# Transformer tower on one core: gate products and query/key splits of the first batch on VectorE, and two bank pairs for the last transposed tiles

## The chip, the cores and the metric

The kernel runs on one core of one Trainium2 chip. A core has five engines with instruction streams of their own: TensorE (PE), VectorE (DVE), ScalarE (ACT), GpSimd (POOL) and SyncE (SP, which only issues DMAs here). They meet by semaphores. PE writes its results to PSUM, whose banks hold 512 float32 values per partition; DVE and ACT read them there, POOL does not touch PSUM in this kernel. The metric is the device time of one execution in microseconds, as the median of several runs.

## The reference

The input is 16 batches of 1024 token numbers. Each batch goes through three parts, all in float32, and every value is compared with this computation:

```
h = table[ids] @ W_e2h + b
for i in range(6):                        # convolutions of width 3 along the tokens
    a, g = split(conv1d(h, conv_w[i]) + conv_b[i])
    h = (a * sigmoid(g) + h) * 0.7071
h = h @ W_h2e + b
x = layernorm(h)
q1, k1, q2, k2, v = x @ Wq1, x @ Wk1, x @ Wq2, x @ Wk2, x @ Wv      # 8 heads of 16
attn1, attn2 = softmax(q1 k1 / 4), softmax(q2 k2 / 4)
alpha = gate(mean, std, max, min of attn1 and attn2 over windows of 4 rows)
h = h + (alpha * attn1 + (1 - alpha) * attn2) @ v @ Wo
h = h + ffn(layernorm(h))                 # layernorm, one expert with gelu, a last matmul with gelu
```

## The kernel before

**Loop and steps.** A loop goes over the batches. In each batch 16 units (two kinds of attention times eight heads) have 8 tiles of 128 rows each, so there are `STEPS` = 128 steps. A step on PE is `scores` (queries against keys, 128 x 1024 values into `ps_s`), `weighted` (exponentials times v, into `ps_o`) and `scores_t` (the transposed tile, keys against queries, into `ps_t`). DVE takes the row maxima out of `ps_s` and the minima, ACT sums the squares and, with `exp_t`, takes the exponential of the transposed tile out of `ps_t` into one of four slots of `exps`. The transposed tile lags 12 steps (`LAG_T`) behind the scores, the weighted sum 14 (`LAG_V`). Into the gaps of the steps a plan sets the side tasks: the rest of the batch before (gate, output projection, feed-forward, `POST`) and the preparation of the batch after (`PRE`: gather, six convolution layers, layer norm, projections).

**Preparation.** The first batch has nobody to be prepared beside, so before the loop every engine walks through `PRE` alone (`for tk in PRE: task("pre", 0, tk)`). A layer has four chunks of 256 tokens. PE computes `conva` and `convg` of a chunk (three matmuls each); ACT copies the first half to `va` and takes tanh of the gate half into `ug`; the gate product, four instructions on POOL, writes the next layer's input `xc`: (ug + 1) / 2, times `va`, plus the old `xc`, times 0.7071. A layer's chunk c waits for the products c + 1 of the layer before. `va` and `ug` have two buffers, so `conva` on ACT waits for the product two chunks earlier. After the layers come `h2e` (out of `xc`, with the bias added on DVE into `h_next`), `ln1`, the transposes `xnT`, four `qk` tasks (query and key, two halves each) and `v`. A `qk` task is a matmul, ACT's copy to `stage`, and the split on POOL into three bfloat16 parts: cast, subtract, cast, subtract. SP waits for the second split to load the first unit's queries (`load_q(0)`) and for the fourth to load its keys (`load_k(0)`); the first `scores` of the loop wait for both.

**Tail.** After the loop the last 12 transposed tiles and 14 weighted sums are left. PE issues `scores_t` and `weighted` in turn, ACT the exponentials. Tile 4 is the first of the last unit: it also waits for the row of maxima, `mrow`, which POOL splits, DVE transposes and SP stores with four DMAs. DVE collects `ps_o` after weighted sums 5 and 13 (`unit`); then the last batch's `POST` follows as a chain.

**Order.** Side tasks are counted per engine: `ENGINES` lists for each kind of task which engines take part, `Side.upto` counts an engine's tasks up to a given one, and `wait_side` waits for that count. `wait_own` lets a task wait for the engine's own task before, and `chain` lets an instruction wait for the one before it in a task. In the preparation and the tail the side tasks go round three banks (`ps_w` and the two of `ps_t`), in the loop they have `ps_w` alone.

Of the kernel before, what the change touches and what calls it, by code (L numbers as in the profile page):

```python
# [20 lines left out]
ALU = mybir.AluOpType  # L21
ACT = mybir.ActivationFunctionType
AX = mybir.AxisListType.X

P = 128
# [6 lines left out]
STEPS = U * T  # L32
# [21 lines left out]
def two(kind):  # L54
# [18 lines left out]
    "ln1": ("dve", "pool"), "xnT": ("pe", "act"), "qk": ("pe", "act", "pool"), "v": ("pe", "dve"),  # L73
}
READER = {k: ("dve" if "dve" in v else "act") for k, v in ENGINES.items() if "pe" in v and len(v) > 1}

# [71 lines left out]


class Side:  # L150

# [4 lines left out]
    def upto(self, phase, i, eng, task):  # L156
        tasks = PHASES[phase]
        n = 0 if task is None else tasks.index(task) + 1
        count = sum(eng in ENGINES[t[0]] for t in tasks[:n])
        if phase == "pre":  # L160
            return count
        count += sum(eng in ENGINES[t[0]] for t in PRE)
        return i * sum(eng in ENGINES[t[0]] for t in BODY) + count


def tower_kernel(nc, ids, table, consts, w_e2h, b_e2h, conv_w, conv_b, w_h2e, b_h2e, wq1, wk1, wq2, wk2, wv, wo,
# [4 lines left out]
    with ExitStack() as ctx:  # L171
# [108 lines left out]
        def bank_of(phase, task):  # L280
# [5 lines left out]
            return (ps_w[:, :], ps_t[:, 0, :], ps_t[:, 1, :])[users.index(task) % 3]  # L286

        def wait_bank(eng, phase, i, task):

            task = ("fc2", 1) if task[0] == "fc2p" else task  # L290
            users = [t for t in PHASES[phase] if t[0] in READER]
            at = users.index(task) - (1 if phase == "body" else 3)
            if at >= 0:
                wait_side(eng, phase, i, READER[users[at][0]], users[at])
            elif phase != "pre":
                wait_side(eng, phase, i, "act")
                wait_side(eng, phase, i, "dve")

        def wait_own(eng, phase, i, name, task):

            tasks = PHASES[phase]
            before = [t for t in tasks[:tasks.index(task)] if name in ENGINES[t[0]]]
            if before or phase != "pre":
                wait_side(eng, phase, i, name, before[-1] if before else None)
# [18 lines left out]
        def _(sp):  # L323
# [44 lines left out]
            for dst, src in weight_loads:  # L368
                sp.dma_start(dst, src).then_inc(s_load, 16)
            wait_side(sp, "pre", 0, "pool", QK[0][1])  # L370
            load_q(0)
            wait_side(sp, "pre", 0, "pool", QK[0][3])
            load_k(0)
# [29 lines left out]
        def _(pe):  # L403
# [13 lines left out]

            def scores_t(i, n):

                m = (n - LAG_T) % STEPS  # L420
                u, t = m // T, m % T
                if t == 0:
                    pe.wait_ge(s_mrow, i * (U * 64) + 64 * (n // T + 2))
                pe.wait_ge(s_exp, i * STEPS + n + 1)
                for c in range(2):
                    last = mm(ps_t[:, c, :], kst[:, u % RING, P * t:P * t + P],
                              qst[:, u % RING, 512 * c:512 * c + 512])
                last.then_inc(s_st, 1)
# [28 lines left out]
            def task(phase, i, tk):  # L457
# [76 lines left out]
                elif kind in ("conva", "convg"):  # L534
                    _, l, c = tk
                    if l == 0:
                        w("act", ("e2h", min((CH * c + CH) // 512, 1)))
                    else:
                        w("pool", ("convg", l - 1, min(c + 1, NC - 1)))
                    g = kind == "convg"  # L540
# [3 lines left out]
                elif kind == "h2e":  # L544
                    w("pool", ("convg", LAYERS - 1, NC // 2 * (tk[1] + 1) - 1))
                    for q in range(4):
# [34 lines left out]
            for n in range(LAG_V):  # L581
                if n < LAG_T:
                    scores_t(NB, n)
                weighted(NB, n, phase="tail")
# [5 lines left out]
        def _(act):  # L590
# [11 lines left out]

            def exp_t(i, n):
                act.wait_ge(s_pv, i * STEPS + n + 1)
                act.wait_ge(s_st, i * STEPS + n + 1)
                nc.scalar.activation(exps[:, n % RING, :], ps_t[:, :, :].rearrange("p c q -> p (c q)"), ACT.Exp,  # L606
                                     scale=0.5).then_inc(s_exp, 1)
# [7 lines left out]
            def task(phase, i, tk):  # L615
# [57 lines left out]
                elif kind in ("conva", "convg"):  # L673
                    _, l, c = tk
                    k = CONV.index(tk) // 2
                    if kind == "conva" and k >= 2:
                        w("pool", CONV[2 * (k - 2) + 1])
                    if kind == "conva":
# [6 lines left out]
                elif kind == "qk":  # L685
                    _, a, which, k = tk
                    at = QK[a].index(tk)
                    if at >= 2:
                        w("pool", QK[a][at - 2])
                    elif phase == "body":  # L690
                        w("pool", None)
# [15 lines left out]
            for tk in PRE:  # L707
                task("pre", 0, tk)
            with act.Fori(0, NB // E) as group:
                for e in range(E):  # L710
# [9 lines left out]
            for n in range(LAG_T):  # L720
                exp_t(NB, n)
            for tk in TAIL:
# [4 lines left out]
        def _(dve):  # L727
# [34 lines left out]
            def moments(i, src, k, tiles=range(T)):  # L762
# [6 lines left out]
                return last  # L769

            def task(phase, i, tk):
                kind = tk[0]
                if "dve" not in ENGINES[kind]:
                    return
# [101 lines left out]
        def _(pool):  # L876
# [37 lines left out]
            def task(phase, i, tk):  # L914
                kind = tk[0]
                w = lambda of, t: wait_side(pool, phase, i, of, t)
                if kind == "gather":
# [8 lines left out]
                    return  # L926
                if "pool" not in ENGINES[kind]:
                    return
# [114 lines left out]
            for tk in PRE[1:]:  # L1043
                task("pre", 0, tk)
            per = 0
            for tk in BODY:
# [63 lines left out]
```

## Time and profile before

| | |
|---|---|
| median of three runs | 5753.43 us (5746.42 to 5753.47) |
| profiled execution | 5751.02 us, its span 5749.1 us |
| busy in the span | PE 5173.5, ACT 5228.8, DVE 5052.4, POOL 2419.3 us |
| mean granted clock of PE | 0.965 |

The busy times are sums over the whole span, nearly all of it the loop, in which PE, ACT and DVE are each busy for some nine tenths. They say nothing of the preparation and the tail, which are read from their own stretches of the timeline. A busy matmul is not one at full rate: the granted clock stands beside it, 1.00 for 2.4 GHz and 0.50 for 1.2 GHz.

### The profile page before, as it was taken

The numbers are of one execution on the slowest core, as the hardware profiler recorded it, in microseconds if no ns is written. First come the engines' busy times: TensorE is split into PE (matmuls) and PEld (weight loads), VectorE is DVE, ScalarE is ACT, GpSimd is POOL, SyncE is SP. The second block draws the span as 40 slices with busy tenths as digits, with TensorE's granted clock in tenths as the row PEclk, the third lists the DMA queues.
The fourth block names the chain that finished last, engine by engine and source line by source line (L and its number), as shares of the span: only waits on it lengthen the run. The fifth ranks groups of instructions, "written<-read, shape, count | busy, mean of one in ns | idle before, by whom it ended". The sixth has DMA issues, their size and how long they took to land.

```text
span 5749.1 us, 118743 instructions
## 1 busy us (share of the span) xinstructions
PE 5173.5 (90%) x33798; PEld 2439.7 (42%) x33798; DVE 5052.4 (88%) x7409; ACT 5228.8 (91%) x7937; POOL 2419.3 (42%) x4456
## 2 busy tenths in 40 slices
PE   6999989989898998989889898998989899898996
PEld 4443434344353443435344353443434344343442
DVE  2989899998999999899998999999898998989982
ACT  2999999999999999999989999999999999999994
POOL 6525344252533525344352543525354352533523
PEclk8999999999999999999999999999999999999997
DMA  1111111111111111111111111111121111212110
GB/s 40 19 21 32 18 32 21 22 28 19 31 21 32 19 20 32 18 32 21 23 28 21 32 18 32 20 19 32 19 34 18 25 26 20 32 21 29 21 22 13
DMA packets 140246, 140.63 MB, mean 24 GB/s; under 512 B 64524, under 2 KB 83596, under 8 KB 139468
## 3 DMA queue, kind: packets, MB, share of 16 engines
q1 hardware_dynamic: 134428, 123.99, 15.5%
q0 software_dynamic: 4352, 8.92, 0.7%
q8 instruction: 289, 4.73, 0.3%
q14 instruction: 361, 2.96, 0.2%
q10 hardware_dynamic: 816, 0.02, 0.0%
HBM read 21.26 MB, written 8.91 MB: 5 GB/s over the span
## 4 chain that ended last, share of the span: by engine, by line
PE 42%; ACT 21%; issue 18%; DVE 11%; POOL 7%; ACTq 1%; DVEq 0%; POOLq 0%; DMA 0%; SPq 0%
PE ps_w L405 18%; PE ps_t L405 10%; ACT junk L599 9%; PE ps_o L405 8%; ACT exps L606 7%; PE ps_s L405 6%; DVE neg_s L744 5%; DVE rowmin L752 2%; ACT hpre L610 2%; DVE bn L764 1%; ACT chan L610 1%; ACT stage L610 1%; POOL part L890 1%; POOL odif L978 1%; POOL o L978 0%
## 5 line engine op out<-in xcount | busy, mean ns | idle before, releaser
L744 DVE TENSOR_SCALAR_CACHE_REDUCE neg_s<-ps_s 128x1024 f32<-128x1024 f32 x2048 | 2490.4, 1216 | 407.6 <-PE ps_s L405 329.9
L752 DVE TENSOR_REDUCE rowmin<-neg_s 128x1 f32<-128x1024 f32 x2049 | 2479.1, 1210 | 0.0
L599 ACT ACTIVATE junk<-neg_s,negmax 128x1024 bf16<-128x1024 f32 x2048 | 2354.6, 1150 | 78.9 <-DVE neg_s L744 72.7
L606 ACT ACTIVATE exps<-ps_t 128x1024 f32<-128x1024 f32 x2060 | 2112.2, 1025 | 145.7 <-PE ps_t L405 139.0
L405 PE MATMUL ps_o<-exps,v_cur 128*32 128x256 f32 x16512 | 1355.1, 401 | 199.3 <-DVE o_raw L760 164.6
L405 PE MATMUL ps_t<-qst,kst 99*128 99x512 bf16 x4120 | 1276.4, 392 | 212.0 <-ACT exps L606 208.9
L405 PE MATMUL ps_s<-kst,qst 96*128 96x512 bf16 x4096 | 1246.8, 386 | 18.3 <-DMA kst<-part 14.4
L405 PE MATMUL ps_w<-xc,cw 128*128 128x256 f32 x4704 | 1166.8, 384 | 4.4 <-DVE h L800 3.4
L405 PEld LDWEIGHTS ps_w<-xc,cw 128*128 128x128 f32 x4704 | 898.0, 192 | 225.9 <-DVE h L800 11.3
L405 PEld LDWEIGHTS ps_o<-exps,v_cur 128*32 128x32 f32 x16512 | 329.7, 109 | 1108.6 <-issue 629.7
L890 POOL TENSOR_SCALAR ctmp<-ug 128x256 f32<-128x256 f32 x408 | 164.6, 404 | 1470.1 <-ACT ug L681 1451.3
L405 PEld LDWEIGHTS ps_t<-qst,kst 99*128 99x128 bf16 x4120 | 236.3, 97 | 1124.6 <-issue 592.3
L405 PEld LDWEIGHTS ps_s<-kst,qst 96*128 96x128 bf16 x4096 | 397.7, 99 | 449.2 <-issue 173.2
L599 ACT ACTIVATION_READ_ACCUMULATOR junk<-neg_s,negmax 128x1 f32 x2048 | 408.1, 199 | 0.0
L890 POOL TENSOR_SCALAR mparts<-negmax 128x8 bf16<-128x8 f32 x256 | 51.4, 201 | 745.0 <-DVE neg_s L744 704.4
L1013 POOL TENSOR_TENSOR ctmp<-ctmp,va 128x256 f32<-128x256 f32 x408 | 297.4, 729 | 34.1
L1014 POOL TENSOR_TENSOR ctmp<-ctmp,xc 128x256 f32<-128x256 f32 x408 | 278.7, 683 | 32.0
L681 ACT ACTIVATE ug<-ps_w,cb_half 128x256 f32<-128x256 f32 x392 | 187.1, 477 | 80.9 <-PE ps_w L405 80.8
L610 ACT ACTIVATE va<-ps_w,cb 128x256 f32<-128x256 f32 x392 | 186.0, 474 | 66.9 <-PE ps_w L405 51.7
L405 PE MATMUL ps_w<-hpre,fc2s 128*128 128x512 f32 x264 | 156.4, 715 | 62.5 <-ACT hpre L661 62.5
L890 POOL TENSOR_SCALAR xc<-ctmp 128x256 f32<-128x256 f32 x408 | 166.4, 408 | 66.5 <-POOL ctmp L1014 66.5
L744 DVE DVE_READ_ACCUMULATOR neg_s<-ps_s 128x1 f32 x2048 | 169.8, 83 | 0.0
(183 smaller groups left out, 3871.2 us busy)
## 6 DMA issues: line engine op xcount, KB each, us to landing
qst<-part SPq DMA_DIRECT2D x257, 96.0 KB, 2.7
kst<-part SPq DMA_DIRECT2D x257, 96.0 KB, 2.9
qst<-part SPq DMA_DIRECT2D x257, 64.0 KB, 2.8
kst<-part SPq DMA_DIRECT2D x257, 64.0 KB, 2.8
qst<-mrow SPq DMA_DIRECT2D x1028, 1.5 KB
out_dram<-z SPq DMA_DIRECT2D x17, 512.0 KB, 3.2
qst<-part SPq DMA_DIRECT2D x257, 32.0 KB, 2.4
kst<-part SPq DMA_DIRECT2D x257, 32.0 KB, 2.5
```

The lines of the kernel that those rows point to most:

```text
L405: return nc.tensor.matmul(dst, lhs, rhs, start=start, stop=stop, **kw)
L599: nc.scalar.activation(junk[:, n % 2, :], neg_s[:, n % SLOTS_S, :], ACT.Exp, scale=-1.0, bias=negmax[:, r, t:t + 1], accum_out=sumsq[:, r, ...
L606: nc.scalar.activation(exps[:, n % RING, :], ps_t[:, :, :].rearrange("p c q -> p (c q)"), ACT.Exp, scale=0.5).then_inc(s_exp, 1)
L610: return nc.scalar.activation(dst, src, ACT.Identity, **kw)
L681: last = nc.scalar.activation(ug[:, c % 2, :], bank[:, CH:2 * CH], ACT.Tanh, scale=0.5, bias=cb_half[:, 2 * l + 1:2 * l + 2])
L744: nc.vector.tensor_scalar(neg_s[:, n % SLOTS_S, :], ps_s[:, n % 2, :], -1.0, None, ALU.mult, ALU.min, accum_out=negmax[:, r, t:t + 1]).the ...
L752: nc.vector.tensor_reduce(rowmin[:, r, t:t + 1], neg_s[:, m % SLOTS_S, :], axis=AX, op=ALU.max, negate=True).then_inc(s_min, 1)
L764: last = nc.vector.bn_stats(bn[:, t, :], src[:, t, :])
L890: return nc.gpsimd.tensor_scalar(*args)
L978: last = tt(dst[:, :, :].rearrange("p t (h d) -> p h t d", h=H), o_units[:, H * a:H * a + H, :, 0:HD], of(recip, a).unsqueeze(3).to_broadc ...
L1013: chain(i, tt(ctmp[:, 1, :], ctmp[:, 0, :], va[:, c % 2, :], ALU.mult))
L1014: chain(i, tt(ctmp[:, 2, :], ctmp[:, 1, :], x_in, ALU.add))
```

## The change

In the preparation, and only there, the gate products and the query/key splits are done by DVE. A table `FIRST` names the engines of the two kinds of task there, and a function `engines(phase, kind)` replaces the look-ups in `ENGINES` for that phase. Every wait for these tasks names DVE instead of POOL, and ACT and POOL each wait for all of DVE's preparation before they enter the loop. DVE's new instructions do the same arithmetic in the same order. In the tail, the odd transposed tiles go to the first two banks of `ps_s`, which the loop's scores no longer use. Tile n there waits for the exponential two tiles back instead of one, and for the loop's last row maximum.

```diff
+FIRST = {"convg": ("pe", "act", "dve"), "qk": ("pe", "act", "dve")}
...
+def engines(phase, kind):
+
+    return FIRST.get(kind, ENGINES[kind]) if phase == "pre" else ENGINES[kind]
...
+        def bank_t(phase, n):
+
+            if phase == "tail" and n % 2:
+                return ps_s[:, 0, :].rearrange("p (c q) -> p c q", c=2)
+            return ps_t[:, :, :]
...
-            wait_side(sp, "pre", 0, "pool", QK[0][1])
+            wait_side(sp, "pre", 0, "dve", QK[0][1])
             load_q(0)
-            wait_side(sp, "pre", 0, "pool", QK[0][3])
+            wait_side(sp, "pre", 0, "dve", QK[0][3])
             load_k(0)
...
-                pe.wait_ge(s_exp, i * STEPS + n + 1)
+                if phase == "tail" and n:
+                    pe.wait_ge(s_max, i * STEPS + 2)
+                    pe.wait_ge(s_exp, i * STEPS + n)
+                else:
+                    pe.wait_ge(s_exp, i * STEPS + n + 1)
+                bank = bank_t(phase, n)
                 for c in range(2):
-                    last = mm(ps_t[:, c, :], kst[:, u % RING, P * t:P * t + P],
+                    last = mm(bank[:, c, :], kst[:, u % RING, P * t:P * t + P],
                               qst[:, u % RING, 512 * c:512 * c + 512])
...
-                        w("pool", ("convg", l - 1, min(c + 1, NC - 1)))
+                        w(FIRST["convg"][2] if phase == "pre" else "pool", ("convg", l - 1, min(c + 1, NC - 1)))
...
+            wait_side(act, "body", 0, "dve")
             with act.Fori(0, NB // E) as group:
...
+            def first(tk):
+
+                wait_side(dve, "pre", 0, "act", tk)
+                if tk[0] == "convg":
+                    _, l, c = tk
+                    x_in = xc[:, l % 2, 1 + CH * c:1 + CH * c + CH]
+                    x_out = xc[:, (l + 1) % 2, 1 + CH * c:1 + CH * c + CH]
+
+                    chain(0, nc.vector.tensor_scalar(ctmp[:, 0, :], ug[:, c % 2, :], 1.0, 0.5, ALU.add, ALU.mult))
+                    chain(0, nc.vector.tensor_tensor(ctmp[:, 1, :], ctmp[:, 0, :], va[:, c % 2, :], ALU.mult))
+                    chain(0, nc.vector.tensor_tensor(ctmp[:, 2, :], ctmp[:, 1, :], x_in, ALU.add))
+                    return nc.vector.tensor_scalar(x_out, ctmp[:, 2, :], RES, 1.0, ALU.mult, ALU.mult)
+                _, a, which, k = tk
+                dst = part[:, a, which, :, 512 * k:512 * k + 512]
+                chain(0, nc.vector.tensor_copy(dst[:, 0, :], stage[:, k, :]))
+                chain(0, nc.vector.tensor_tensor(srest, stage[:, k, :], dst[:, 0, :], ALU.subtract))
+                chain(0, nc.vector.tensor_copy(dst[:, 1, :], srest))
+                return nc.vector.tensor_tensor(dst[:, 2, :], srest, dst[:, 1, :], ALU.subtract)
...
             for tk in PRE[1:]:
                 task("pre", 0, tk)
+            wait_side(pool, "body", 0, "dve")
```

On DVE, the end of the preparation before the change: the two `h2e` additions, layer norm, the two copies of v, and then the loop.

```order
L846 MEMSET kst 3x4096 [waits s_dchain]
L814 TENSOR_TENSOR h_next<-ps_t,row 128x512 [waits side_pe,s_init,s_load]
L814 TENSOR_TENSOR h_next<-ps_t,row 128x512 [waits side_pe]
L764 BN_STATS bn<-h_next 128x6 [waits side_dve]
L764 BN_STATS bn<-h_next 128x6 x7
L768 BN_AGGR mv<-bn 128x2 [waits s_dchain]
L768 BN_AGGR mv<-bn 128x2 x7
L823 COPY v_next<-ps_w 128x32x16 [waits side_pe]
L823 COPY v_next<-ps_t 128x32x16 [waits side_pe]
```

On DVE after the change, from the last of 24 gate products on to the loop, with the first of four splits (`part` is the split's result, `stage` ACT's copy; `side_dve` is DVE's own count).

```order
L798 TENSOR_SCALAR ctmp<-ug 128x256 [waits side_act,side_dve]
L799 TENSOR_TENSOR ctmp<-ctmp,va 128x256 [waits s_dchain]
L800 TENSOR_TENSOR ctmp<-ctmp,xc 128x256 [waits s_dchain]
L801 TENSOR_SCALAR xc<-ctmp 128x256 [waits s_dchain]
L856 TENSOR_TENSOR h_next<-ps_t,row 128x512 [waits side_pe] x2
L783 BN_STATS bn<-h_next 128x6 [waits side_dve]
...
L804 CAST part<-stage 128x512 [waits side_act,side_dve]
L805 TENSOR_TENSOR ctmp<-stage,part 128x512 [waits s_dchain]
L806 CAST part<-ctmp 128x512 [waits s_dchain]
L807 TENSOR_TENSOR part<-ctmp,part 128x512 [waits s_dchain]
...
L865 COPY v_next<-ps_w 128x32x16 [waits side_pe]
```

The 24 products stand ahead of both additions into `h_next`, and the four splits ahead of the copies of v; POOL keeps only the four instructions of layer norm there.

On PE, the tail before the change, from the last unit's first tile (the one with `s_mrow`) backwards by two tiles: every transposed tile writes `ps_t`.

```order
L405 MATMUL ps_t<-qst,kst 128x512 [waits s_exp]
L405 MATMUL ps_t<-qst,kst 128x512
L405 MATMUL ps_o<-exps,v_cur 32x256 [waits s_exp]
L405 MATMUL ps_o<-exps,v_cur 32x256 x3
L405 MATMUL ps_t<-qst,kst 128x512 [waits s_exp,s_mrow]
```

The same place after the change.

```order
L417 MATMUL ps_s<-qst,kst 128x512 [waits s_exp,s_max]
L417 MATMUL ps_s<-qst,kst 128x512
L417 MATMUL ps_o<-exps,v_cur 32x256 [waits s_exp]
L417 MATMUL ps_o<-exps,v_cur 32x256 x3
L417 MATMUL ps_t<-qst,kst 128x512 [waits s_exp,s_max,s_mrow]
L417 MATMUL ps_t<-qst,kst 128x512
L417 MATMUL ps_o<-exps,v_cur 32x256 [waits s_exp]
L417 MATMUL ps_o<-exps,v_cur 32x256 x3
L417 MATMUL ps_s<-qst,kst 128x512 [waits s_exp,s_max]
```

The order of the work is the same; the tiles alternate between `ps_s` and `ps_t`, and tile 4 keeps its wait for the row of maxima.

## Rows read from the trace of the kernel before

**Rows 1.** Stretches: length, busy time (count) by engine, clock, DMA share, GB/s
```profile
26.80:95.50 68.70, 64.23 (x297) 54.94 (x297) 0.69 (x1) 22.49 (x49) 53.15 (x96) 0.99 0.00 1
95.50:131.70 36.20, 11.00 (x40) 7.33 (x40) 4.36 (x19) 3.58 (x6) 19.82 (x20) 0.59 0.10 12
...
5636.50:5664.80 28.30, 25.37 (x136) 4.74 (x136) 2.87 (x6) 14.90 (x16) 1.53 (x8) 0.52 0.01 1
```

**Rows 2.** Timeline of the convolutions: start, length, engine, line, instruction [idle before]
```profile
33.18 1.27 PEld L405 LDWEIGHTS ps_w<-xc,cw 128*128 128x128 f32 x6
...
37.07 1.27 PEld L405 LDWEIGHTS ps_w<-xc,cw 128*128 128x128 f32 x6
...
90.05 0.40 POOL L890 TENSOR_SCALAR ctmp<-ug 128x256 f32<-128x256 f32 x1 [0.18 <-POOL xc L890]
90.33 0.47 ACT L681 ACTIVATE ug<-ps_w,cb_half 128x256 f32<-128x256 f32 x1
...
92.81 0.40 POOL L890 TENSOR_SCALAR ctmp<-ug 128x256 f32<-128x256 f32 x1 [0.18 <-POOL xc L890]
...
95.53 2.05 PE L405 MATMUL ps_t<-wh2e,xc 128*128 128x128 f32 x8 [4.39 <-POOL xc L890]
```

**Rows 3.** DVE by line, 85 to 132 us: busy us, mean ns, idle before
```profile
L814 DVE TENSOR_TENSOR h_next<-ps_t,row 128x512 f32<-128x512 f32 x2 | 1.4, 692 | 77.8 <-PE ps_t L405 77.8
L823 DVE COPY v_next<-ps_w 128x512 f32<-128x512 f32 x1 | 0.7, 692 | 14.0 <-PE ps_w L405 14.0
...
L768 DVE BATCH_NORM_AGGREGATE mv<-bn 128x2 f32<-128x6 f32 x8 | 0.6, 153 | 0.1
```

**Rows 4.** DVE by line, whole span
```profile
L793 DVE COPY winm<-ps_w 64x256 f32<-64x256 f32 x17 | 7.1, 416 | 21.5 <-PE ps_w L405 21.5
```

**Rows 5.** Timeline of DVE at the start
```profile
15.67 3.47 DVE L846 MEMSET kst<- 3x4096 bf16 x1 [0.91 <-DVE xc L842]
```

**Rows 6.** Timeline of the splits and the loop's entry
```profile
111.62 0.62 POOL L890 TENSOR_SCALAR part<-stage 128x512 bf16<-128x512 f32 x1 [4.84 <-ACT stage L610]
...
127.95 1.84 SPq L343 DMA_DIRECT2D kst<-part  x3
...
131.78 1.03 PE L405 MATMUL ps_s<-kst,qst 96*128 96x512 bf16 x2 [14.39 <-DMA kst<-part]
```

**Rows 7.** Timeline of the tail: tiles 4, 10 and 11 on PE, collection on DVE
```profile
5645.51 1.01 PE L405 MATMUL ps_t<-qst,kst 99*128 99x512 bf16 x2 [0.25 <-ACT exps L606]
...
5658.74 1.04 PE L405 MATMUL ps_t<-qst,kst 99*128 99x512 bf16 x2 [0.16 <-ACT exps L606]
...
5659.71 1.08 PE L405 MATMUL ps_o<-exps,v_cur 128*32 128x256 f32 x8
5659.88 1.02 ACT L606 ACTIVATE exps<-ps_t 128x1024 f32<-128x1024 f32 x1 [1.19 <-PE ps_t L405]
...
5660.95 1.03 PE L405 MATMUL ps_t<-qst,kst 99*128 99x512 bf16 x2 [0.16 <-ACT exps L606]
...
5664.85 0.45 DVE L760 STREAM_TRANSPOSE o_raw<-ps_o 128x256 f32<-128x256 f32 x1 [14.52 <-PE ps_o L405]
```

**Rows 8.** Maxima's DMAs: issues in the timeline; GB/s in 40 slices, 5642 to 5644
```profile
5639.00 3.06 SPq L350 DMA_DIRECT2D qst<-mrow  x4
...
GB/s 14 0 0 0 0 0 0 0 0 0 0 0 0 1 20 9 0 0 0 0 0 0 0 0 0 0 0 0 0 0 0 0 0 0 0 0 0 0 0 0
```

**Rows 9.** Stretches of the loop, first and last batch, as rows 1
```profile
135.00:137.00 2.00, 2.00 (x14) 0.47 (x12) 1.69 (x5) 2.00 (x4) 1.39 (x3) 0.89 0.14 34
...
5591.00:5600.00 9.00, 8.97 (x44) 2.11 (x44) 7.98 (x10) 7.40 (x11) 7.82 (x10) 0.50 0.04 14
5600.00:5602.00 2.00, 2.00 (x20) 0.94 (x16) 1.80 (x4) 1.90 (x3) 0.08 (x1) 0.96 0.67 206
```

**Rows 10.** Two batches of the loop, as rows 1
```profile
2238.88:2584.75 345.87, 317.06 (x2072) 147.15 (x2070) 314.13 (x460) 322.71 (x490) 143.95 (x268) 0.97 0.17 24
3962.13:4303.40 341.27, 310.89 (x2072) 145.12 (x2070) 313.72 (x460) 322.58 (x490) 143.99 (x268) 0.98 0.17 25
```

More of the change, by code:

```diff
@@ L158, in upto @@
         n = 0 if task is None else tasks.index(task) + 1
-        count = sum(eng in ENGINES[t[0]] for t in tasks[:n])
+        count = sum(eng in engines(phase, t[0]) for t in tasks[:n])
         if phase == "pre":
             return count
-        count += sum(eng in ENGINES[t[0]] for t in PRE)
+        count += sum(eng in engines("pre", t[0]) for t in PRE)
         return i * sum(eng in ENGINES[t[0]] for t in BODY) + count
@@ L301, in wait_own @@
             tasks = PHASES[phase]
-            before = [t for t in tasks[:tasks.index(task)] if name in ENGINES[t[0]]]
+            before = [t for t in tasks[:tasks.index(task)] if name in engines(phase, t[0])]
             if before or phase != "pre":
@@ L416, in scores, with scores_t @@
                 last.then_inc(s_scores, 1)
-            def scores_t(i, n):
+            def scores_t(i, n, phase="body"):
                 m = (n - LAG_T) % STEPS
@@ L544, in task @@
                 elif kind == "h2e":
-                    w("pool", ("convg", LAYERS - 1, NC // 2 * (tk[1] + 1) - 1))
+                    w(FIRST["convg"][2] if phase == "pre" else "pool",
+                      ("convg", LAYERS - 1, NC // 2 * (tk[1] + 1) - 1))
                     for q in range(4):
@@ L582, in _ @@
                 if n < LAG_T:
-                    scores_t(NB, n)
+                    scores_t(NB, n, phase="tail")
                 weighted(NB, n, phase="tail")
@@ L601, in squares, with exp_t @@
                                      accum_out=sumsq[:, r, t:t + 1]).then_inc(s_sq, 1)
-            def exp_t(i, n):
+            def exp_t(i, n, phase="body"):
                 act.wait_ge(s_pv, i * STEPS + n + 1)
                 act.wait_ge(s_st, i * STEPS + n + 1)
-                nc.scalar.activation(exps[:, n % RING, :], ps_t[:, :, :].rearrange("p c q -> p (c q)"), ACT.Exp,
+                nc.scalar.activation(exps[:, n % RING, :], bank_t(phase, n).rearrange("p c q -> p (c q)"), ACT.Exp,
                                      scale=0.5).then_inc(s_exp, 1)
@@ L688, in task @@
                     if at >= 2:
[L689 removed]
+                        w(FIRST["qk"][2] if phase == "pre" else "pool", QK[a][at - 2])
                     elif phase == "body":
@@ L720, in _ @@
             for n in range(LAG_T):
-                exp_t(NB, n)
+                exp_t(NB, n, phase="tail")
             for tk in TAIL:
@@ L769, in moments @@
                 return last
+            def first(tk):
[14 more added lines that the diff above has]
+                return nc.vector.tensor_tensor(dst[:, 2, :], srest, dst[:, 1, :], ALU.subtract)
             def task(phase, i, tk):
                 kind = tk[0]
-                if "dve" not in ENGINES[kind]:
+                if "dve" not in engines(phase, kind):
+                    return
+                if phase == "pre" and kind in FIRST:
+                    wait_own(dve, phase, i, "dve", tk)
+                    first(tk).then_inc(side_sem["dve"], 1)
                     return
@@ L926, in task @@
                     return
-                if "pool" not in ENGINES[kind]:
+                if "pool" not in engines(phase, kind):
                     return
```

2 lines of the change are left out of this document (1 added, 1 removed).

## The prediction

> **What bounds the kernel now.** I read the stages first: one table of busy time for stretches before and after the loop over batches [rows 1]. The reader should see that the change acts in three. From 26.8 to 95.5 us the convolutions of the first batch run: PE is busy 64.23 of 68.7 us, POOL 53.15, DVE 0.69. From 95.5 to 131.7 us the first batch is normalised, projected and split: POOL has 19.82 us, DVE 4.36. From 5636.5 to 5664.8 us the last twelve transposed tiles run: PE 25.37, ACT 14.90 of 28.3 us. The loop between executes the same instructions before and after, so it moves as a whole when the preparation ends earlier.
>
> Then the timeline of the convolutions [rows 2]. Early, PE sets the pace: three groups of matmuls, one and a half chunks, start 37.07 - 33.18 = 3.89 us apart, so 2.59 us a chunk. Late, POOL sets it: its chunks start 92.81 - 90.05 = 2.76 us apart. The projection after the last layer starts at 95.53, when POOL's last gate product has ended.
>
> Then DVE's own rows for prices [rows 3, 4], the split stage [rows 6], and the tail [rows 7]: a transposed tile starts on PE every (5660.95 - 5645.51) / 7 = 2.21 us. In each step ACT's exponential takes 1.02 us, and PE, at 1.2 GHz, waits for it to empty the one pair of banks and then fills them again.
>
> **The gate products.** 24 chunks of four POOL instructions (96 in [rows 1]) go to DVE. The trace has no DVE instruction from SBUF to SBUF of this kind, so I bound it by the nearest rows. A 256-wide copy out of PSUM took 0.416 us [rows 4], a 512-wide copy and a 512-wide add out of PSUM 0.69 us [rows 3]: 0.35 (half of the latter) to 0.43. I take 0.43. A wait for DVE's own previous instruction cost 0.1 us where batch-norm aggregation waited [rows 3]. A chunk is then 4 x (0.43 + 0.10) = 2.1 us, under PE's 2.59, so PE hides it with 0.47 us to spare. 24 x 2.59 = 62.2 us from 26.8 is 89.0; then 0.2 us to ACT (5659.88 - 5659.71 = 0.17 from PE's going on to the exponential [rows 7]), 0.47 for the last tanh [rows 2], 2.1 for the last chunk: 91.8 instead of 95.4, where POOL's last product ended. **Gain 3.5 us** (3.2 to 4.0 at the two prices). What is late next is PE. The add of the first output half, which now stands on DVE behind the last chunk (0.69 us), lies beside the second half's matmuls.
>
> Those matmuls ran 2.05 us after PE had waited 4.39 us [rows 2], and the stretch that they open was granted 0.59, the one before 0.99 [rows 1]; at 2.4 GHz they take half. PE now waits some 1.7 us only. I take two thirds of the 1.0: **0.6 us** (0 to 1.0).
>
> **The query/key splits.** Four splits of four instructions ran on POOL from 111.62 until the loads of k were issued at 127.95: 16.3 us in a row [rows 6]. On DVE each has two 512-wide casts and two 512-wide subtractions. The subtractions I price at 0.68 (the add's 0.69, hardly less from SBUF); the casts between 0.53 (512 elements at the 1.08 ns per element between the 256- and 512-wide copies, nothing for the start) and 0.69; I take 0.59. A split is 2 x 0.59 + 2 x 0.68 + 4 x 0.10 = 2.94 us, four are 11.8. **Gain 4.5 us** (3.7 with 0.69 throughout, 7.8 with 0.53 and free waits). The stage tiles are ready in time: ACT refills one after each split, 0.6 us against a split of 2.9.
>
> The Trainium skill (VectorE: DVE Perf Modes, "The perf-mode tier table") says that float32 copies and scalar operations from SBUF to SBUF run at twice the rate of two-tensor operations. By that page a cast would be an estimated 0.41 us and the splits would gain 5.9 us, the gate products 0.3 us at the end of the last chunk; no row here shows it, and the sum does without.
>
> The two copies of v now stand on DVE behind the splits: 1.4 us. They lie beside the 131.78 - 127.95 = 3.8 us in which k lands [rows 6]; if k landed in 1.4 us they would be bare. POOL's and ACT's new waits at the loop's entry end with these copies. Behind POOL's is the gather for the next batch, which waits for SP's ids, and those are issued after k in any case. SP's two waits only change semaphore.
>
> Preparation: 3.5 + 0.6 + 4.5 = **8.6 us**.
>
> **The last twelve tiles.** With two bank pairs, tile n needs the exponential of n - 2. Tiles 0 to 3 then run ahead, but tile 4 is the first that reads the last unit's row of maxima, and keeps its wait. Those four DMAs are issued until 5639.00 + 3.06 = 5642.1; their bytes end in the slices (0.05 us each) from 5642.65 to 5642.80, so 5642.8 is the earliest [rows 8]. k's loads released PE 2.0 us after their issuing ended [rows 6], which would be 5644.1. I take 5643.5, where tile 4 began at 5645.51. So of four tiles' lead all but 2.0 us is lost to this DMA.
>
> From there PE does not stop. At 1.2 GHz it needs 0.97 us for a tile (5659.71 - 5658.74), and 5660.95 - 5659.71 - 0.16 of waiting = 1.08 from the weighted sum to the next tile [rows 7]: 2.05 us a step against 2.21. Now the clock. In the loop, after a stall, PE worked nearly without a gap on the same kinds of tiles at 0.50 for nine microseconds up to 5600, then was granted 0.96; at the loop's entry, where PE began at 131.78 [rows 6], the mean of 0.89 from 135 to 137 puts the rise near 135.4, after 3.7 us of work [rows 9]. In the tail before, with a gap in every step, it stayed low, 0.52 over the stretch [rows 1]. The gaps go, so I expect the rise between these two, after some 6 us. At 2.4 GHz a step of PE is half of 2.05, as long as ACT's 1.02; with some handing over, 1.1.
>
> Six us hold 2.9 steps, the other 4.1 take 4.5: tile 11 starts at 5654.0, and the 3.9 us from it to DVE's collection shrink to 2.5, the exponential's 1.02 and half of the rest, so that this is at 5656.5 instead of 5664.85 [rows 7]. **Gain 8.3 us** (7.0 to 9.4 for a rise after 9 or 3.7 us). ACT's exponentials only move up, and what follows is a chain of DVE, POOL and short matmuls that is the same.
>
> **Sum.** 8.6 + 8.3 = 16.9 us. The profiled execution took 5751.02 us (span 5749.1, 1.9 around it): 5734.1. The median of the three runs is 5753.43, 2.4 above the profile; they lie from 5746.42 to 5753.47.
>
> **Rivals.** *The tail stays at 1.2 GHz.* For: 25.37 busy of 28.3 us did not raise it [rows 1]. Against: nearly without gaps the loop's stretch rose [rows 9]. Seven steps of 2.05 from 5643.5 and the 3.9 us from tile 11 to the collection end at 5661.8: gain 3.1, total 11.7, 5739.3 us. The opposite, 2.4 GHz from tile 4 on, gains 11.2: 5731.2 us.
>
> *The loop gives it back.* Batches are not equal: one takes 345.87 us at a mean clock of 0.97, another 341.27 at 0.98 [rows 10]. An earlier start lets the slow stretches of the clock fall elsewhere in each batch. For: these two differ by 4.6 us, and there are 16. Against: the three runs, with the same loop, lie within 7 us. Half a microsecond more per batch is 8 us: 5742 us, no change.
>
> *DVE pays a flush at each chained instruction.* For: the one chained memset began 0.91 us after its predecessor [rows 5]. Against: the aggregation's 0.1 us [rows 3]. With 0.91 a chunk is 4 x 1.34 = 5.4 us, 24 of them 129 us instead of 68.5, the splits 24.7 instead of 16.3; less the tail's gain that is +60, 5811 us. PE is overtaken from 0.22 us per wait, the kernel becomes slower from about 0.35. The Trainium skill (VectorE: DVE Perf Modes, "The DRAIN you can't avoid") speaks for this one: the pipe empties after every operation, and eight copies of 693 ns took 13.88 us. The aggregation's row disagrees with a gap of that size.
>
> **How the numbers follow.** Forecast 0.58, tail at 1.2 GHz 0.20, tail at 2.4 GHz 0.06, loop gives it back 0.12, flush 0.04. A measurement of this kernel tells 0.2% from no change, 11.5 us, so faster is under 5741.9. The forecast lies there but for an upper tail of 0.02, the fast tail wholly, the tail at 1.2 GHz three times in four (2.6 us of margin, where the runs lie up to 3.5 from their middle): 0.56 + 0.06 + 0.15 = 0.77, and 0.01 of the rest. Slower is the flush, 0.04; no change 0.18. The forecast's own range adds the bounds of the terms and half the runs' spread: 5725 to 5740. For 8 times in 10 I go to 5722 (7.8 for the splits and the fast tail) and to 5744 (the tail at 1.2 GHz, DVE at its dear prices, a long run).
>
> **What would show it.** Right: DVE chunks near 2.1 us with PE's starts 2.59 apart to the end; the projection near 91.9; k's loads near 118.5; tile 4 of the tail near 5643.5 less the shift of 8.6, waiting for the DMA of the maxima; the clock rising some 6 us later. Wrong: DVE chunks over 2.6 us, a loop longer by more than 8 us, or a tail whose tiles stay 2.05 us apart.

## The result and the profile after

The changed kernel takes 5719.16 us (median of 5 runs, 5716.94 to 5729.13), the kernel before on the same chip 5751.40: ratio 0.9947, 95% interval 0.9936 to 0.9958. That is 32 us, where 17 were forecast, and the time lies below the forecast's range. The profiled executions, spans of 5749.1 and 5715.0 us, differ by 34.1.

The first view is the table of stretches, as in [rows 1]: first of the changed kernel, then the loop alone of the kernel before. The cuts are the same in both: the end of the gate products, the first scores, the first of the last twelve transposed tiles, DVE's last collection, the end.

```profile
core 0: us, PE busy (x) PEld busy (x) DVE busy (x) ACT busy (x) POOL busy (x), PEclk, DMA share, GB/s
27.00:91.80 64.80, 63.40 (x297) 55.47 (x297) 34.71 (x97) 23.40 (x49) 0.00 (x0) 1.00 0.00 1
91.80:120.30 28.50, 10.52 (x41) 6.70 (x41) 13.59 (x36) 3.58 (x6) 5.67 (x4) 0.67 0.12 15
120.30:5612.78 5492.48, 5012.43 (x33120) 2336.88 (x33120) 5021.41 (x7344) 5159.28 (x7822) 2302.76 (x4284) 0.98 0.17 25
5612.78:5629.99 17.21, 16.08 (x136) 3.80 (x136) 2.86 (x7) 14.14 (x16) 1.53 (x8) 0.90 0.01 1
5629.99:5715.00 85.01, 37.84 (x178) 28.34 (x178) 7.42 (x24) 23.03 (x39) 27.26 (x29) 0.69 0.02 6
```

```profile
131.78:5636.52 5504.74, 5029.22 (x33121) 2341.56 (x33121) 5022.19 (x7344) 5162.00 (x7822) 2302.72 (x4284) 0.97 0.17 25
5636.52:5664.85 28.33, 25.36 (x136) 4.73 (x136) 2.86 (x7) 14.90 (x16) 1.53 (x8) 0.52 0.01 1
5664.85:5749.10 84.25, 37.15 (x178) 27.72 (x178) 7.30 (x24) 22.39 (x38) 27.26 (x29) 0.68 0.02 6
```

The reader should see three gains. The first scores come at 120.30 instead of 131.78 [rows 6]: 11.5 us. The loop takes 5492.5 instead of 5504.7: 12.3 us, though DVE, ACT and POOL execute the same instructions there (the counts agree) for the same busy time within 3 us; PE's busy time fell by 17 us and its clock rose from 0.97 to 0.98. The tail takes 17.2 instead of 28.3: 11.1 us, at a clock of 0.90 instead of 0.52. The rest costs 0.8 more.

Now the preparation. The timeline of DVE and PE at the end of the convolutions answers to [rows 2]: start, length, engine, line, instruction, idle time before.

```profile
84.93 0.29 DVE L798 TENSOR_SCALAR ctmp<-ug 128x256 f32<-128x256 f32 x1 [1.05 <-ACT ug L699]
...
85.26 0.42 DVE L799 TENSOR_TENSOR ctmp<-ctmp,va 128x256 f32<-128x256 f32 x1
...
85.72 0.43 DVE L800 TENSOR_TENSOR ctmp<-ctmp,xc 128x256 f32<-128x256 f32 x1
86.18 0.30 DVE L801 TENSOR_SCALAR xc<-ctmp 128x256 f32<-128x256 f32 x1
...
87.53 0.29 DVE L798 TENSOR_SCALAR ctmp<-ug 128x256 f32<-128x256 f32 x1 [1.05 <-ACT ug L699]
...
91.81 1.13 PE L417 MATMUL ps_t<-wh2e,xc 128*128 128x128 f32 x8 [1.42 <-DVE xc L801]
```

Chunks start 87.53 - 84.93 = 2.60 us apart, which is PE's pace; each takes DVE 86.48 - 84.93 = 1.55 us. The projection ran 1.13 us at a granted clock of 1.00, behind 1.42 us of waiting.

The splits, as in [rows 6]:

```profile
106.96 0.43 DVE L804 CAST part<-stage 128x512 bf16<-128x512 f32 x1 [10.87 <-ACT stage L628]
107.42 0.69 DVE L805 TENSOR_TENSOR ctmp<-stage,part 128x512 f32<-128x512 f32 x1
...
108.14 0.43 DVE L806 CAST part<-ctmp 128x512 bf16<-128x512 f32 x1
...
108.61 0.69 DVE L807 TENSOR_TENSOR part<-ctmp,part 128x512 bf16<-128x512 f32 x1
...
109.33 0.43 DVE L804 CAST part<-stage 128x512 bf16<-128x512 f32 x1
...
116.45 1.84 SPq L355 DMA_DIRECT2D kst<-part  x3
...
120.30 1.03 PE L417 MATMUL ps_s<-kst,qst 96*128 96x512 bf16 x2 [8.60 <-DMA kst<-part]
```

From the first split to k's loads it is 9.5 us, where POOL took 16.3. Each instruction begins 0.03 us after its predecessor's end.

The tail, as in [rows 7, 8]: tiles 0, 1, 2, 3, 4, 5 and 6 on PE, the DMAs of the maxima, DVE's last collection.

```profile
5612.78 0.60 PE L417 MATMUL ps_t<-qst,kst 99*128 99x512 bf16 x2 [1.47 <-ACT exps L624]
...
5613.89 0.93 PE L417 MATMUL ps_s<-qst,kst 99*128 99x512 bf16 x2
...
5615.27 3.06 SPq L362 DMA_DIRECT2D qst<-mrow  x4
...
5615.77 1.03 PE L417 MATMUL ps_t<-qst,kst 99*128 99x512 bf16 x2
...
5617.63 0.61 PE L417 MATMUL ps_s<-qst,kst 99*128 99x512 bf16 x2
...
5619.42 0.60 PE L417 MATMUL ps_t<-qst,kst 99*128 99x512 bf16 x2 [0.61 <-DMA qst<-mrow]
...
5620.52 0.60 PE L417 MATMUL ps_s<-qst,kst 99*128 99x512 bf16 x2
...
5621.63 0.60 PE L417 MATMUL ps_t<-qst,kst 99*128 99x512 bf16 x2
...
5629.99 0.45 DVE L779 STREAM_TRANSPOSE o_raw<-ps_o 128x256 f32<-128x256 f32 x1 [7.70 <-PE ps_o L417]
```

The clock was low for tiles 1 and 2 only (a pair of matmuls 0.93 and 1.03 us instead of 0.60). Tile 4 waited for the maxima; the last wait of 0.61 us is that DMA's. Behind it tiles start 1.11 us apart.

What remained open was the loop: why should it be shorter at all?

### The profile page after: what moved, and what is told of

It is laid out like the page before. It is cut to its first block, busy times and chain, and to the rows that moved or that the text cites. A ratio compares the mean times of both kernels' runs of the same rounds, so it can differ in the third digit from the quotient of the medians.

```text
span 5715.0 us, 118724 instructions
## 1 busy us (share of the span) xinstructions
PE 5146.8 (90%) x33798; PEld 2434.6 (43%) x33798; DVE 5095.0 (89%) x7521; ACT 5226.9 (91%) x7937; POOL 2352.0 (41%) x4344
## 4 chain that ended last, share of the span: by engine, by line
PE 42%; ACT 20%; issue 19%; DVE 11%; POOL 5%; ACTq 1%; DVEq 0%; POOLq 0%; DMA 0%; SPq 0%
PE ps_w L417 18%; PE ps_t L417 10%; ACT junk L617 9%; PE ps_o L417 8%; ACT exps L624 6%; PE ps_s L417 6%; DVE neg_s L763 6%; DVE rowmin L771 2%; ACT hpre L628 2%; DVE bn L783 1%; ACT stage L628 1%; ACT chan L628 1%; POOL odif L1020 1%; POOL o L1020 1%; DVE mv L787 0%
## 5 line engine op out<-in xcount | busy, mean ns | idle before, releaser
L1055 POOL TENSOR_TENSOR ctmp<-ctmp,va 128x256 f32<-128x256 f32 x384 | 279.9, 729 | 32.1
L1056 POOL TENSOR_TENSOR ctmp<-ctmp,xc 128x256 f32<-128x256 f32 x384 | 262.5, 684 | 30.1
```

Of the source, the lines that this page charges most:

```text
L1055: chain(i, tt(ctmp[:, 1, :], ctmp[:, 0, :], va[:, c % 2, :], ALU.mult))
L1056: chain(i, tt(ctmp[:, 2, :], ctmp[:, 1, :], x_in, ALU.add))
```

## The experiments

Before each table of results: every time is a median, a ratio stands against the kernel before on the same chip, with its 95% interval. "Entry" (the first scores), "loop" (to the first of the last twelve tiles) and "tail" (to DVE's last collection) are of the one profiled execution; runs of one kernel differ by up to 19 us from each other, and since entry and new tail hardly vary from profile to profile, most of that must be the loop. So the median speaks for the time, the profile for entry and tail (the profiled execution of e8 took 5727.8 us, its longest, that of e13 5743.3, its second shortest).

**The parts, and the entry alone.** e1 has only the tail's change (the first batch's work back on POOL), e2 only the preparation's:

```diff
 e1: -FIRST = {"convg": ("pe", "act", "dve"), "qk": ("pe", "act", "dve")}
     +FIRST = {"convg": ("pe", "act", "pool"), "qk": ("pe", "act", "pool")}
 e2: -            if phase == "tail" and n % 2:
     +            if False:
     (and scores_t waits for the exponential n + 1 again)
```

e3 is the changed kernel with three chained DVE memsets (2 x 4096 and 2800 elements wide) ahead of the last split, so that the loop begins when it did before; e4 is the kernel before with one POOL memset (2200 wide) at the same place.

> Only the tail's bank pairs alternate; gate products and splits are on POOL as before. All theories: tile 0 to DVE's last collection takes 17 us instead of 28.3, nothing changes ahead of the loop. Clock theory (the loop's length hangs on when it is entered, counted from PE's first matmul, because the clock's slow stretches fall in other places of each batch): the loop is entered as before, so it takes its 5505 us, total 5740. Rival, a lighter loop (the moved work itself makes the loop shorter): 5740 too if it is the preparation that does it, 5728 if the tail does. Rival, luck (the loop varies from run to run and the two kernels' medians merely fell apart): 5740, with runs 4 us to either side.

> Both kinds of preparation work on DVE, the tail as before. All theories: first scores of the loop at 120.3 us, tail 28.3 us. Clock theory and lighter loop: the loop takes 5492 us as with the whole change, total 5751 - 11.5 - 12 = 5728. Luck: 5740 with runs 4 us to either side.

> The whole change, and three zero memsets of 10992 elements in all on DVE ahead of the last split (neg_s is zero there anyway), which delay the loop's entry by 11.5 us, to where it was before. Clock theory: the loop goes back to 5505 us, total 5719 + 11.5 + 12 = 5743. Lighter loop: 5731. Luck: 5731 with runs 4 us to either side.

> The kernel before with one more memset on POOL (2200 elements, about 2 us, of o_raw, which holds that value anyway) ahead of the last split, so that the loop is entered 2 us later. Clock theory: an entry that stands to the clock's changes as the changed kernel's does shortens the loop by some 12 us, total 5751 + 2 - 12 = 5741: added work that makes the kernel faster. Lighter loop and luck: 5753.

| kernel | us | ratio | entry | loop | tail |
|---|---|---|---|---|---|
| e1 tail only | 5741.1 | 0.9984 (0.9975 to 0.9993) | 130.7 | 5504.7 | 17.2 |
| e2 preparation only | 5728.9 | 0.9965 (0.9952 to 0.9979) | 119.4 | 5493.6 | 26.0 |
| e3 changed, entry 11 us later | 5729.8 | 0.9969 (0.9957 to 0.9981) | 131.3 | 5496.3 | 17.2 |
| e4 before, entry 1 us later | 5748.3 | 0.9998 (0.9989 to 1.0007) | 132.9 | 5507.7 | 23.4 |

The tail is worth 9.4 us and shortens nothing else. The preparation brings 21.6 us (12 to 28 by its interval), though its entry is only 12 earlier: by the medians the other 10 are the loop's. e3 begins its loop when the kernel before does and keeps the short loop: e1, with nearly the same entry and the same tail, takes 11.3 us longer. So the theory that the entry's time decides falls. It looked as if the moved work itself made the loop shorter.

**Gate products or splits, and the place of the code.** e5 moves only the gate products, e6 only the splits. e7 and e8 move no work: memsets of one column in idle time push the loop's code back in its engine's program, on DVE of the kernel before (e7), on POOL of the changed one (e8), by the 112 instructions that the change moves from POOL to DVE. The waits that the change adds to DVE's program are not made up for.

```diff
 e5: +FIRST = {"convg": ("pe", "act", "dve"), "qk": ("pe", "act", "pool")}   (old tail)
 e6: +FIRST = {"convg": ("pe", "act", "pool"), "qk": ("pe", "act", "dve")}   (old tail)
 e7:              dve.sem_inc(s_max, 2)
     +            for k in range(112):
     +                nc.vector.memset(neg_s[:, 0, k:k + 1], 0.0)
 e8:              pool.sem_inc(s_pv, 2)
     +            for k in range(112):
     +                nc.gpsimd.memset(o_raw[:, 0, k:k + 1], 1.0)
```

> Only the 24 gate products of the preparation are on DVE; the four splits and the tail are as in the kernel before. The entry of the loop comes 4.6 us earlier (gate products 3.7, the rest the h2e behind them). Loop shortened by the moved gate products (96 of the 112 moved instructions): 5736. Loop shortened by the moved splits: 5746. Loop length a matter of chance from kernel to kernel: anything from 5736 to 5746.

> Only the four query/key splits of the preparation are on DVE; gate products and tail as in the kernel before. The entry comes 6.8 us earlier. Loop shortened by the moved splits (what DVE and POOL have done last when the loop begins): 5734. Loop shortened by the gate products: 5744. Chance: anywhere from 5734 to 5744.

> The kernel before with 112 one-column memsets more on DVE, in its idle time at the start, so that DVE's loop stands as far behind the start of its program as in the changed kernel; no work is moved. The place of DVE's loop in its program decides the loop's length: 5741. The work decides, or the place of POOL's loop: 5751. Chance: 5741 to 5751.

> The changed kernel with 112 one-column memsets more on POOL, in its idle time at the start, so that POOL's loop stands as far behind the start of its program as in the kernel before; no work is moved. The place of POOL's loop decides the loop's length: 5729. The work decides, or the place of DVE's loop: 5719. Chance: 5719 to 5729.

| kernel | us | ratio | entry | loop | tail |
|---|---|---|---|---|---|
| e5 gate products only | 5739.4 | 0.9983 (0.9974 to 0.9992) | 126.7 | 5506.4 | 28.4 |
| e6 splits only | 5737.2 | 0.9976 (0.9965 to 0.9986) | 125.0 | 5497.3 | 28.3 |
| e7 before, DVE + 112 | 5745.7 | 0.9991 (0.9982 to 1.0000) | 131.1 | 5505.9 | 24.6 |
| e8 changed, POOL + 112 | 5720.7 | 0.9943 (0.9929 to 0.9956) | 119.3 | 5503.8 | 17.2 |

Inconclusive for the work: e5 and e6 each gain 8 us more than their entries, together 16, where both moved at once gave 10. e7 gains 7 us by the medians with nothing moved but the place of DVE's code, but its interval reaches 1.0000. Nor does it stand where it was meant to: with separate waits counted, the loop's first row maximum is DVE's recorded instruction 48 in the kernel before, 160 in e7 and 187 in the changed kernel. So no run puts the old preparation at the changed kernel's place. This shift of POOL's code does nothing that shows.

**Is it the clock?** e9 and e10 give TensorE spare matmuls where it waits in each batch: ahead of the weighted sums of steps 46 and 110, and of the fc2 product.

```diff
+            def busy(i, n, count):
+                pe.wait_ge(s_max, i * STEPS + n + 2)
+                u, t = n // T, n % T
+                for k in range(count):
+                    mm(ps_s[:, (n + 1) % 2, 512 * (k % 2):512 * (k % 2) + 512],
+                       qst[0:KSC, u % RING, P * t:P * t + P], kst[0:KSC, u % RING, 0:512])
...
                         scores(i, n)
+                        if n in {46: 8, 110: 10}:
+                            busy(i, n, {46: 8, 110: 10}[n])
                         weighted(i, n)
...
+                            if tk == ("fc2", 0):
+                                busy(i, n, 10)
                             task("body", i, tk)
```

> The kernel before, with spare matmuls for TensorE at three places of every batch where it waits 2.7 to 4 us for DVE or ACT (8, 10 and 10 of 128x512, into the score bank that was just read; results overwritten). If the clock that falls in these waits is what lengthens the steps behind them (45, 46, 81, 110, 111: together 2.5 to 3 us per batch above their shortest), the loop loses some 45 us: 5706. If the spare matmuls don't keep the clock up, or end late: 5751 or more. For the question what shortened the loop: if it is only where the low clock falls in each batch, this kernel and its twin of the changed kernel have equal loops and differ by the entry and the tail, 22.6 us; if the loops differ by something else, they stay 32 us apart.

> The changed kernel with the same spare matmuls. Low clock as the only cause: 5684, 22.6 us below its twin of the kernel before. Loops that differ by something else: 32 us below its twin (5674 if that has 5706). Spare matmuls that don't keep the clock up: 5719 or more.

Both became slower: 5800.9 us (1.0093, 1.0079 to 1.0106) and 5774.2 us (1.0046, 1.0032 to 1.0059). They lie 26.7 us apart, between the 22.6 and the 32 that the theories gave, so they don't decide. Why they are slow stands in PE's timeline of e9, first batch, step 46:

```profile
256.07 3.38 PE L405 MATMUL ps_s<-kst,qst 96*128 96x512 bf16 x8 [2.38 <-DVE neg_s L755]
259.38 1.08 PE L405 MATMUL ps_o<-exps,v_cur 128*32 128x256 f32 x8
```

The spare matmuls needed a score bank that DVE read last of all, so they waited too, and then stood at the low clock (3.38 us for eight, granted 0.54) in the way of the weighted sums.

**The place of DVE's loop.** e11 and e12 are the changed kernel with 28 and 64 of e7's memsets, e13 the kernel before with 56. e14 keeps the spare matmuls at the fc2 product alone, 12 of them.

> The changed kernel with 28 one-column memsets more on DVE in its idle time at the start: no work moves, but DVE's loop stands 28 instructions later in its program, and the idle times of 0.25 to 0.36 us that DVE shows in the loop without waiting for anything fall at other places of the eight written-out batches. If these places decide how often TensorE's clock is low behind step 45: a loop anywhere from that of the changed kernel to that of the kernel before, 5719 to 5731, and another value than with 64. If the place doesn't matter and the preparation itself shortens the loop: 5719, within 2 us.

> The same with 64 memsets. Places decide: 5719 to 5731, and another value than with 28. Preparation decides: 5719, within 2 us.

> The kernel before with 56 memsets more on DVE at the start. Places decide: anywhere from 5739 to 5752, and another value than the 5746 that 112 gave. Preparation decides: 5751, within 2 us.

> The changed kernel with 12 spare matmuls of 128x512 in every batch at one place only, ahead of the fc2 product, where TensorE waits 4 us for ACT. With 10 of them there the two steps behind took 0.8 us less per batch, since the clock was low for 0.4 us there instead of 4.5: 12 to 13 us in 16 batches, 5707, if that gain stays. If the next batches' low clocks give it back: 5719. If 12 end later than ACT: 5725.

| kernel | us | ratio | entry | loop | tail |
|---|---|---|---|---|---|
| e11 changed, DVE + 28 | 5731.7 | 0.9968 (0.9956 to 0.9980) | 119.9 | 5504.1 | 17.2 |
| e12 changed, DVE + 64 | 5726.2 | 0.9953 (0.9940 to 0.9967) | 119.3 | 5503.0 | 17.2 |
| e13 before, DVE + 56 | 5751.7 | 1.0002 (0.9993 to 1.0011) | 132.3 | 5500.1 | 23.3 |
| e14 changed, spare at fc2 | 5710.5 | 0.9929 (0.9916 to 0.9943) | 120.1 | 5486.0 | 17.2 |

Twenty-eight tiny memsets in idle time, 0.4 us of work more than 10 us ahead of DVE's next instruction, cost 12.5 us by the medians; entry and tail are those of the changed kernel. With them the change is worth 18.5 us, near what its entry (11.9) and its tail (9.4) give. e12's 7 us are not clear of the noise, and e13, shifted too, took the time of the kernel before, as it would if the place did not matter.

What does the place change? DVE's timelines, where DVE was idle and waited for nothing ("issue"). The kernel before, in batches 0 and 8 (the same written-out code, passed twice), then the changed kernel, batches 3 and 11, then e11, batches 5 and 13:

```profile
247.16 1.23 DVE L744 TENSOR_SCALAR_CACHE_REDUCE neg_s<-ps_s 128x1024 f32<-128x1024 f32 x1 [0.27 <-issue]
...
3002.16 1.22 DVE L744 TENSOR_SCALAR_CACHE_REDUCE neg_s<-ps_s 128x1024 f32<-128x1024 f32 x1 [0.26 <-issue]
```

```profile
1266.38 1.22 DVE L763 TENSOR_SCALAR_CACHE_REDUCE neg_s<-ps_s 128x1024 f32<-128x1024 f32 x1 [0.25 <-issue]
...
4006.39 1.23 DVE L763 TENSOR_SCALAR_CACHE_REDUCE neg_s<-ps_s 128x1024 f32<-128x1024 f32 x1 [0.26 <-issue]
```

```profile
1959.76 1.22 DVE L763 TENSOR_SCALAR_CACHE_REDUCE neg_s<-ps_s 128x1024 f32<-128x1024 f32 x1 [0.26 <-issue]
...
4711.58 1.22 DVE L763 TENSOR_SCALAR_CACHE_REDUCE neg_s<-ps_s 128x1024 f32<-128x1024 f32 x1 [0.26 <-issue]
```

They are the row maxima of steps 43 to 45, where DVE also has the batch-norm statistics, shortly before PE waits for DVE at step 46. The idle time returns in the second pass over the same code, and wanders from batch to batch of the eight when the code is shifted. In e7 it falls into the filler itself, after 41 of the 112 memsets:

```profile
19.21 0.64 DVE L851 MEMSET neg_s<- 128x1 f32 x41
20.25 2.04 DVE L851 MEMSET neg_s<- 128x1 f32 x71 [0.40 <-issue]
```

**Blocks.** Counted over all of DVE's recorded instructions, waits and register instructions included, these places are 63 (e7), 319 (before), 2879 (changed kernel) and 4544 (e11): each 63 or 64 and a multiple of 128. (Most of DVE's other unexplained idle times in the loop, 0.23 to 1.0 us at steps 48 and 112, stand at these steps in every kernel without spare matmuls.) e15 and e16 shift the changed kernel and e11 by 256 more.

```diff
+            for k in range(256):        (e16: 284)
+                nc.vector.memset(neg_s[:, 0, k:k + 1], 0.0)
```

> The changed kernel with 256 one-column memsets more on DVE at the start. In the traces the idle times of 0.25 to 0.40 us that move with DVE's code stand at its recorded instructions 63 (e7), 319 and 5184 (before), 2879 (changed kernel), 4160 and 4544 (e11): 63 or 64 and a multiple of 128, all but one of 256. If blocks of 256 instructions set them, a shift by 256 puts them at the same instructions of the loop as in the changed kernel: an idle time of 0.25 us in batches 3 and 11 where the changed kernel has it, and the time of the changed kernel, 5719, within 3 us. If any shift just draws another value: 5719 to 5732 and other places.

> The changed kernel with 284 such memsets, 256 more than the 28 of e11. Blocks of 256: the idle times of e11 again, in batches 5 and 13, and its time, 5732, within 3 us. Any shift draws another value: 5719 to 5732 and other places.

e15 took 5723.1 us (0.9952, 0.9938 to 0.9965), e16 5730.4 us (0.9964, 0.9950 to 0.9977). DVE's idle time is back where the changed kernel has it, in batches 3 and 11 (e15's timeline):

```profile
1269.67 1.22 DVE L763 TENSOR_SCALAR_CACHE_REDUCE neg_s<-ps_s 128x1024 f32<-128x1024 f32 x1 [0.26 <-issue]
```

In e16 it is in batches 5 and 13, as in e11, and the filler itself has two, at instructions 63 and 191. So these idle times are placed by a count of DVE's instructions. In all the traces, those that move stand in the first pass at 63 or 64 and a multiple of 128, but for one in e4 (instruction 1752). The times follow, e16's within the 3 us expected, e15's 4 us off: 5719 and 5723 with one placing, 5732 and 5730 with the other.

The Trainium skill (Runtime: NRT & Kernel Launch, "Instruction fetch mechanics") says that each engine streams its program in blocks of 256 instructions and that crossing into the next is mostly hidden. The traces agree that something recurs by count of instructions, mostly at multiples of 256, but some of the places (191, 4544) lie halfway between, and 0.20 to 0.40 us show where DVE had no wait to hide them.

All kernels without spare matmuls can be set side by side by where the loop's first row maximum stands among DVE's recorded instructions, modulo 128. An estimate of the loop is the median less entry, tail and 87 us for the rest (for the old tail 26.6 us, the new one's 17.2 and the 9.4 of e1). It is 5494 to 5499 us at 59 and 62 (changed kernel, e2, e3, e8, e15), 5507 to 5508 at 87 (e11, e16), 5506 at 104 (e13), 5502 to 5506 at 48 (the kernel before, e1, e4), and 5499 to 5503 at 32, 39, 68 and 123 (e7, e5, e6, e12). Moved work does not by itself make the loop short: at 87 it is as long as before.

**From 0.3 us to 12.** The idle times alone differ too little: all of DVE's unexplained idle time in the loop is 10 to 13 us in each of these kernels. They may shift PE's waits, and behind those PE's clock is sometimes low. The stretch of batch 5 from the exponential of step 45 to that of step 47, first in the changed kernel, then in e11 (columns as in the first table):

```profile
1954.14:1960.50 6.36, 4.11 (x30) 2.29 (x31) 6.26 (x12) 4.87 (x9) 5.27 (x4) 1.00 0.01 3
```

```profile
1958.81:1968.36 9.55, 6.95 (x30) 3.39 (x31) 7.01 (x14) 4.87 (x9) 7.56 (x9) 0.64 0.01 3
```

The same 30 matmuls took 3.2 us longer at a granted clock of 0.64. This happens in some batches and not in others, in all kernels. The granted clock on record for each execution goes with its time: the changed kernel's runs go from 5716.9 us at 0.971 to 5729.1 at 0.969, those of the kernel before beside e5 to e8 from 5742.1 at 0.967 to 5758.8 at 0.963. That the place of DVE's code moves the changed kernel's time is shown (e11 and e16 against the changed kernel, e8 and e15). That it does so by way of how often the clock is low is what the rows suggest, and no run here isolates it. The idle times that show are not the whole of it either: e12 and e13 have none that moves in the loop, and take 5726 us (the changed kernel: 5719) and 5752 (the kernel before: 5750).

**A faster version.** e14's spare matmuls run while PE would wait for ACT's hidden layer, and the fc2 product behind them keeps the full clock (granted 1.00 against 0.68 in the batch shown). PE's timeline in batch 3, changed kernel, then e14:

```profile
1366.90 0.60 PE L417 MATMUL ps_t<-qst,kst 99*128 99x512 bf16 x2
1371.41 5.31 PE L417 MATMUL ps_w<-hpre,fc2s 128*128 128x512 f32 x8 [3.90 <-ACT hpre L679]
1376.56 0.60 PE L417 MATMUL ps_s<-kst,qst 96*128 96x512 bf16 x2
```

```profile
1366.00 0.61 PE L417 MATMUL ps_t<-qst,kst 99*128 99x512 bf16 x2
1366.44 2.75 PE L417 MATMUL ps_s<-kst,qst 96*128 96x512 bf16 x12
1370.51 3.97 PE L417 MATMUL ps_w<-hpre,fc2s 128*128 128x512 f32 x8 [1.31 <-ACT hpre L688]
1374.31 0.60 PE L417 MATMUL ps_s<-kst,qst 96*128 96x512 bf16 x2
```

From the transposed tile to the next scores it is 1374.31 - 1366.00 = 8.31 us, against 1376.56 - 1366.90 = 9.66 in the changed kernel: eight fc2 matmuls take 3.97 us instead of 5.31. It is the fastest kernel of the study, 5710.5 us, 9 us below the changed one (12 expected).

## Why the prediction was wrong

- **The sum**: 34.1 us between the profiles against 16.9. Of the 17.2 missing, the loop has 12.3, the entry 2.9 (11.5 instead of 8.6), the tail 2.8 (11.1 instead of 8.3); the rest took 0.8 back.
- **The loop "moves as a whole"**: this step failed. It was priced at nothing and is 10 us by the medians of e2 and e3 (12.3 between the two profiles). The rows that spoke against it were there [rows 10]: two batches of the same code differ by 4.6 us. They served a rival in which an earlier entry lets the clock's slow stretches fall elsewhere and the loop gives time back; e3 and e4 show that the entry is not what counts, and the sign was the other one. What had not been considered is that the change puts 112 operations and 27 separate waits more ahead of DVE's loop, and that the loop's time depends on its place. With another 28 instructions the same change took 5731.7 (e11), inside the forecast's range, so how far it fell outside was luck of the place. That the old preparation would have as short a loop at the same place is not shown, and why the place has that effect stays open.
- **Gate products**: right. PE set the pace, 2.60 us a chunk, and the last product ended at 91.67 (91.8 forecast), 3.7 us earlier (3.5). A chunk costs DVE 1.55 us, not 2.1: the price was too high, but hidden.
- **The projection's clock**: 0.9 us instead of 0.6. A wait of 1.42 us did not lower it.
- **Splits**: mis-sized. 6.8 us instead of 4.5. The stated bounds (3.7 to 7.8) hold it, but 7.8 needs the subtractions at 0.53 too: with casts at 0.53 and subtractions at 0.68, as priced, free waits give 6.6. And 512 elements at 1.08 ns are 0.55 us, not 0.53. The casts were faster than either. Of the 2.3 us, eight casts at 0.43 instead of 0.59 are 1.3, sixteen steps of 0.03 instead of 0.10 are 1.1. The Trainium skill (VectorE: DVE Perf Modes, "The perf-mode tier table") was right on the casts: an estimated 0.41, and 0.43 measured, against 0.69 for an operation of two tensors. The table sets SBUF apart from PSUM, and the rows that I had leaned on read PSUM.
- **The flush rival**: dead. Chained instructions stand 0.03 us apart. The Trainium skill (VectorE: DVE Perf Modes, "The DRAIN you can't avoid"), on which the rival leaned, finds no support here; it gives 693 ns for a copy and 13.88 us for eight copies, but does not say that they are the same copies.
- **Tail**: right in the wait, mis-sized in the clock. Right is tile 4 waiting for the DMA of the maxima 6.64 us after tile 0 (7.0 forecast), then 1.11 us a step (1.1). But the clock rose earlier, before tile 4 and not 6 us after it, so the rival "2.4 GHz from tile 4 on" describes what happened: 11.2 us priced, 11.1 between the profiles. e1 gives 9.4 by the medians, since the old tail is not always as long as in [rows 7]: 23.3 to 28.4 us in the eight profiles that have it, where the new one took 17.2 each time.
- **The two copies of v, the loads of k, the waits at the entry**: right, hidden. k still released PE 3.85 us after its issue (3.83 before).

## What to carry to other kernels

A long loop's time can depend on where its code lies in an engine's program: here 28 instructions added ahead of it in idle time cost 0.2%, and 256, which bring the same places back, a third of that by the medians, within the noise. So judge a change outside such a loop by its own stretches of the trace, and shift the loop's code by a few dozen instructions before you call the rest a gain. And a float32 operation from SBUF on DVE with one tensor input is priced neither by POOL's rows nor by DVE's copies out of PSUM.

## What was not expected of the hardware

- DVE idles 0.20 to 0.40 us, without a wait, at places of its program that lie a multiple of 128 recorded instructions apart, give or take one; one shift of POOL's code changed nothing that shows (e8).
- DVE's float32 operations from SBUF: with one tensor 0.29 us for 128x256 and 0.43 for a 128x512 cast to bfloat16, with two 0.43 and 0.69; chained ones 0.03 us apart.
- Spare matmuls in a 4 us wait bought 1.35 us in the batch shown (e14); where they had to wait for DVE themselves too, the kernel lost 50 to 55 us (e9, e10).
